# A two-of-eight mixture layer that computes only the two chosen experts of each token

**Trace summary.** One profiled execution on the slowest core, in us unless ns is written; L12 is line 12 of the kernel. 1 busy time (PEld: TensorE's weight loads), 2 busy tenths in 40 slices (PEclk: granted clock), 3 DMA queues, 4 the chain that ended last, 5 costly groups with the idle time before them and its releaser, 6 DMA issues. The chain is left out here.

```text
span 12160.6 us, 101544 instructions
## 1 busy us (share of the span) xinstructions
PE 9467.9 (78%) x29371; PEld 4724.5 (39%) x29371; DVE 9545.6 (78%) x10609; ACT 7575.7 (62%) x9119; POOL 5843.1 (48%) x2671
## 2 busy tenths in 40 slices
PE   4444589987878878877877877778878877877999
PEld 3322357753333323333333333333333333334776
DVE  7766842219999999999999999999999999995222
ACT  1222233337777777777777777777777777774333
POOL 0000000007677677677677677677677677672000
PEclk7666689999989998999988989998998999988999
DMA  1000000007777777787777777787777777773000
GB/s 51 0 0 0 0 0 0 0 12 271 264 273 257 264 270 260 265 271 264 262 268 263 266 266 266 266 268 265 264 265 266 264 270 262 267 270 109 0 0 14
DMA packets 690914, 2237.67 MB, mean 184 GB/s; under 512 B 106361, under 2 KB 150586, under 8 KB 690538
## 3 DMA queue, kind: packets, MB, share of 16 engines
q1 hardware_dynamic: 690538, 2233.44, 54.5%
HBM read 2216.37 MB, written 16.78 MB: 184 GB/s over the span
## 5 line engine op out<-in xcount | busy, mean ns | idle before, releaser
L1545 POOL TENSOR_TENSOR arena<-arena 128x1024 f32<-128x1024 f32 x2048 | 5063.0, 2475 | 2348.6 <-DVE arena L1672 1882.6
L1334 PE MATMUL psum<-arena,ident 128*128 128x512 f32 x8192 | 4464.3, 671 | 1216.8 <-POOL arena L1545 1209.5
L1672 DVE TENSOR_TENSOR_SCAN arena<-arena,psum 128x1024 f32<-128x1024 f32 x2048 | 4681.7, 2286 | 264.5 <-DVE psum L1662 10.7
L1334 PEld LDWEIGHTS psum<-arena,ident 128*128 128x128 f32 x8192 | 1589.9, 208 | 3754.1 <-POOL arena L1545 2172.3
L1460 ACT ACTIVATE psum<-arena 128x1024 f32<-128x1024 f32 x2048 | 2091.6, 1022 | 1329.3 <-DVE arena L1672 1326.5
L1662 DVE TENSOR_TENSOR psum<-arena,psum 128x1024 f32<-128x1024 f32 x2048 | 2483.7, 1213 | 174.7 <-ACT psum L1460 174.5
L1453 ACT ACTIVATE arena<-arena,m_col 128x1024 f32<-128x1024 f32 x2048 | 2326.1, 1139 | 4.5 <-POOL arena L1571 2.2
L884 ACT ACTIVATE arena<-psum,b 128x512 f32<-128x512 f32 x1024 | 700.9, 687 | 1110.2 <-PE psum L830 1107.8
L1553 POOL TENSOR_TENSOR arena<-arena,minus_one 128x8 f32<-128x8 f32 x88 | 17.9, 204 | 2819.2 <-DVE arena L1642 2819.2
L792 DVE SCALAR_TENSOR_TENSOR arena<-psum,route,arena 128x128 f32<-128x128 f32 x1024 | 286.8, 344 | 1153.3 <-PE psum L840 1146.8
L840 PEld LDWEIGHTS psum<-arena 128*128 128x128 f32 x8192 | 985.8, 198 | 164.2 <-issue 105.3
(11 more groups left out here) (197 smaller groups left out, 8414.5 us busy)
## 6 DMA issues: line engine op xcount, KB each, us to landing
arena<-bc_rows SPq DMA_DIRECT2D x4096, 512.0 KB, 5.1
arena<-tap_rows SPq DMA_DIRECT2D x64, 512.0 KB, 5.3
bc_rows<-arena SPq DMA_DIRECT2D x64, 128.0 KB, 1.9
arena<-in_L_attn_fw_in_W_dram SPq DMA_DIRECT2D x36, 128.0 KB, 6.0
arena<-in_L_attn_bw_in_W_dram SPq DMA_DIRECT2D x36, 128.0 KB, 5.9
x<-in_L_attn_x_dram SPq DMA_DIRECT2D x8, 512.0 KB, 7.2
arena<-in_L_ffn_w_dram SPq DMA_DIRECT2D x2, 2048.0 KB, 8.9
tap_rows<-arena SPq DMA_DIRECT2D x8, 512.0 KB, 3.2
```

The costliest lines, as they stand in the source:

```text
L1334: last = nc.tensor.matmul(y_bank[:, cols[g]], ident[:, :], prod[:, q % BUFS, cols[g]], start=False, stop=(s == STATE - 1))
L1545: pool.tensor_tensor(prod[:, q % BUFS, :], state[:, q % BUFS, :], c_all[:, q % C_BUFS, :], ALU.mult).then_inc(multiplied, 1)
L1672: nc.vector.tensor_tensor_scan(state[:, q % BUFS, along], decay[:, along], driven[:, along], 0.0, ALU.mult, ALU.add).then_inc(scanned, 1)
```

**Timings so far.**

- time, median of 3: 12158.88 us
- profiled execution's own time: 12162.64 us
- its span: 12160.6 us
- busy over the span: PE, DVE, ACT, POOL: 78%, 78%, 62%, 48%
- phase moe1, from the last merge of Mamba to its last multiply: about 1057 us
- largest group on PE in the expert phases: 8192 weight-and-multiply pairs of 128 by 128 (L840), 989.6 us

**Computes.**

```python
def _L1_ffn_ref(x, gate_w, gate_b, w1, b1, w2, b2):      # E = 8, K = 2, H = 512
    weights = softmax(x @ gate_w + gate_b)
    top_w, top_idx = jax.lax.top_k(weights, K)
    top_w = top_w / jnp.sum(top_w, axis=-1, keepdims=True)
    out = jnp.zeros_like(x)
    for e in range(E):
        w_e = jnp.sum(jnp.where(top_idx == e, top_w, 0.0), axis=-1)
        h = gelu(x @ w1[e] + b1[e])                       # 128 -> 512, the exact gelu
        y = h @ w2[e] + b2[e]                             # 512 -> 128
        out = out + w_e[..., None] * y
    return out

x = x + 0.5 * ffn(ln(x))
x = x + rwkv(ln(x))
x = x + 0.5 * ffn(ln(x))
x = x + 0.5 * _L1_ffn_ref(ln(x), ...)                     # phase moe0
x = x + mamba(ln(x))
x = x + 0.5 * _L1_ffn_ref(ln(x), ...)                     # phase moe1
```

**Patch.** Both expert phases are rewritten. All 64 token tiles are normalised and routed at once, with chosen experts, counts and target rows computed on VectorE. GpSimd writes each normalised row twice, once for each chosen expert, by indirect transfers (128 of them, of 128 rows each) into buffers in device memory, in which every expert's rows begin at a multiple of 128. The tokens form 4 chunks, each with a buffer of 39 tiles, so there are 156 tiles of 128 rows whatever the routing. PE and VectorE read each tile's expert into a register and slice the weights by it. A tile is turned, multiplied by w1, given its bias, passed through gelu, turned in four blocks, multiplied by w2 and stored. Then 128 indirect transfers gather two rows for each token, and VectorE adds them into x by their weights. The loops over sequences are unrolled. The core of the diff, with the lines that it adds:

```diff
+        CHUNKS = 4
+        TOKEN_TILES = B * TILES
+        CHUNK_TOKENS = TOKEN_TILES // CHUNKS
+        GROUP = 3
+        CHUNK_GROUPS = 13
+        CHUNK_SLOTS = GROUP * CHUNK_GROUPS
+        assert 2 * CHUNK_TOKENS * P + EXPERTS * (P - 1) < (CHUNK_SLOTS + 1) * P
+        GROUPS = CHUNKS * CHUNK_GROUPS
+        SLOT_TILES = CHUNKS * CHUNK_SLOTS
+        GW = GROUP * C
+        UP_LEAD = 3
+        XS_BUFS = 5
+        FETCH = 8
+        FETCHES = 2 * TOKEN_TILES // FETCH
+        FETCH_RING = TOKEN_TILES // FETCH
...
+        def moe_sync(sp, call):
+            base, tiles_done = call * GROUPS, call * SLOT_TILES
+            def load_rows(g):
+                c = g // CHUNK_GROUPS
+                if g % CHUNK_GROUPS == 0:
+                    sp.wait_ge(rows_sorted[c], 32 * CHUNK_TOKENS * (call + 1))
+                if base + g >= XS_BUFS:
+                    sp.wait_ge(xs_turned, base + g - XS_BUFS + 1)
+                at = g % CHUNK_GROUPS * GROUP * P
+                sp.dma_start(xs_in[:, (base + g) % XS_BUFS, :].rearrange("p (t c) -> p t c", c=C),
+                             sorted_rows[c][at:at + GROUP * P, :].rearrange("(t p) c -> p t c", p=P)).then_inc(xs_loaded[(base + g) % XS_BUFS], 16)
+            def store_rows(g):
+                sp.wait_ge(y_ready, base + g + 1)
+                at = g % CHUNK_GROUPS * GROUP * P
+                sp.dma_start(expert_rows[g // CHUNK_GROUPS][at:at + GROUP * P, :].rearrange("(t p) c -> p t c", p=P),
+                             y_out[:, g % 2, :].rearrange("p (t c) -> p t c", c=C)).then_inc(y_stored[g % 2], 16)
+            if call == 0:
+                sp.wait_ge(zero_made, 1)
+                for c in range(CHUNKS):
+                    sp.dma_start(sorted_rows[c].rearrange("(t p) c -> p t c", p=P),
+                                 zero_row[:, :].unsqueeze(1).to_broadcast([P, CHUNK_SLOTS, C])).then_inc(rows_zeroed, 16)
+            sp.wait_ge(phase_done, moe_phase_index(call))
+            if call == 1:
+                moe_experts_sync(sp)
+            sp.dma_start(b2_row[:, :].rearrange("o (e h) -> o e h", e=EXPERTS)[:, :, 0:C],
+                         a["L1_ffn_b2"].rearrange("(o e) c -> o e c", o=1)).then_inc(b2_loaded, 16)
+            for g in range(XS_BUFS):
+                load_rows(g)
+            for g in range(GROUPS):
+                store_rows(g)
+                if g + XS_BUFS < GROUPS:
+                    load_rows(g + XS_BUFS)
...
+            if call == 0:
+                pool.wait_ge(rows_zeroed, 16 * CHUNKS)
+            pool.wait_ge(moe_xn_ready, (call + 1) * B)
+            pool.wait_ge(slots_ready, call + 1)
+            for t in range(TOKEN_TILES):
+                for k in range(2):
+                    pool.indirect_dma_start(sorted_rows[t // CHUNK_TOKENS], bass.IndirectOffsetOnAxis(slot_index[:, k, t:t + 1].bitcast(U32), 0),
+                                            x_norm[:, t, :], None).then_inc(rows_sorted[t // CHUNK_TOKENS], 16)
+            for c in range(CHUNKS):
+                pool.wait_ge(rows_sorted[c], 32 * CHUNK_TOKENS * (call + 1))
+            for n in range(FETCHES):
+                t = n * FETCH // 2
+                if t % CHUNK_TOKENS == 0:
+                    last = (t // CHUNK_TOKENS + 1) * CHUNK_GROUPS - 1
+                    for g in (last - 1, last):
+                        pool.wait_ge(y_stored[g % 2], 16 * (call * GROUPS // 2 + g // 2 + 1))
+                if n >= FETCH_RING:
+                    pool.wait_ge(combined, call * FETCHES + n - FETCH_RING + 1)
+                for m in range(FETCH):
+                    pool.indirect_dma_start(x_norm[:, (n * FETCH + m) % TOKEN_TILES, :], None, expert_rows[t // CHUNK_TOKENS],
+                                            bass.IndirectOffsetOnAxis(slot_index[:, m % 2, t + m // 2:t + m // 2 + 1].bitcast(U32), 0)
+                                            ).then_inc(fetched[n % FETCH_RING], 16)
+        MOE_STEPS = 34 + FETCHES
...
         def moe_vector(dve, call):
...
+            for i in range(B):
+                for j in range(i * TILES, (i + 1) * TILES):
+                    step = nc.vector.bn_stats(e_stats[:, j, :], x[:, j, :])
+                step.then_inc(e_stats_ready, 1)
+                if i >= 1:
+                    aggregate(i - 1)
+            aggregate(B - 1)
...
+                dve.wait_ge(moe_const, MOE_CONSTANTS)
...
+            link(pick(first_pick, prob[:, :, :], top_first[:, :]))
+            link(nc.vector.scalar_tensor_tensor(prob[:, :, :], first_pick[:, :, :], -2.0, prob[:, :, :], ALU.mult, ALU.add))
+            link(pick(second_pick, prob[:, :, :], top_second[:, :]))
+            nc.vector.tensor_tensor(picked[:, :, :], first_pick[:, :, :], second_pick[:, :, :], ALU.add).then_inc(picked_ready, 1)
+            link(nc.vector.tensor_tensor(r_sum[:, :], top_first[:, :], top_second[:, :], ALU.add))
+            link(nc.vector.reciprocal(r_max[:, :], r_sum[:, :]))
+            nc.vector.scalar_tensor_tensor(share[:, 0, :], top_first[:, :], 0.5, r_max[:, :], ALU.mult, ALU.mult)
+            link(nc.vector.scalar_tensor_tensor(share[:, 1, :], top_second[:, :], 0.5, r_max[:, :], ALU.mult, ALU.mult))
+            dve.wait_ge(counted, call + 1)
+            per_chunk = dict(c=CHUNKS, e=EXPERTS)
+            link(nc.vector.tensor_copy(counts[:, :, :].rearrange("p (c e) t -> p c e t", **per_chunk),
+                                       bank[1][:, :].rearrange("p (c t e) -> p c e t", **per_chunk)))
...
+            nc.vector.tensor_copy(slot_index[:, :, :].bitcast(I32), slot_sum[:, :, :]).then_inc(slots_ready, 1)
...
+            nc.vector.tensor_scalar(expert_at[:, :].bitcast(I32), expert_sum[:, :], float(HID), None, ALU.mult).then_inc(table_ready, 1)
+            base, tiles_done = call * GROUPS, call * SLOT_TILES
+            dve.wait_ge(table_ready, call + 1)
+            dve.wait_ge(b1_copied, (call + 1) * EXPERTS)
+            def turned_rows(g):
+                dve.wait_ge(xs_turned, base + g + 1)
+                nc.vector.tensor_copy(xs_T[:, g % 2, :], bank[0][:, 0:GW]).then_inc(xsT_ready, 1)
+            def add_bias(t):
+                at = dve.value_load(expert_at[0:1, t:t + 1].bitcast(I32), min_val=0, max_val=(EXPERTS - 1) * HID)
+                up_bank = bank[1 + t % UP_LEAD]
+                dve.wait_ge(up_ready, tiles_done + t + 1)
+                nc.vector.tensor_tensor(up_bank[:, :], up_bank[:, :], b1_rows[:, bass.ds(at, HID)], ALU.add).then_inc(biased, 1)
+            def expert_out(g):
+                dve.wait_ge(expert_ready, base + g + 1)
+                if g >= 2:
+                    dve.wait_ge(y_stored[g % 2], 16 * ((call * GROUPS + g) // 2))
+                nc.vector.tensor_copy(y_out[:, g % 2, :], bank[6 + g % 2][:, 0:GW]).then_inc(y_ready, 1)
+            for g in range(2):
+                turned_rows(g)
+            for t in range(UP_LEAD):
+                add_bias(t)
+            for t in range(SLOT_TILES):
+                g, k = divmod(t, GROUP)
+                if k == 1 and g + 2 < GROUPS:
+                    turned_rows(g + 2)
+                if t + UP_LEAD < SLOT_TILES:
+                    add_bias(t + UP_LEAD)
+                if k == 1 and g >= 1:
+                    expert_out(g - 1)
+            expert_out(GROUPS - 1)
+            for n in range(FETCHES):
+                dve.wait_ge(fetched[n % FETCH_RING], 16 * FETCH * (2 * call + n // FETCH_RING + 1))
+                for k in range(2):
+                    for m in range(FETCH // 2):
+                        t = n * FETCH // 2 + m
+                        step = nc.vector.scalar_tensor_tensor(x[:, t, :], x_norm[:, (2 * t + k) % TOKEN_TILES, :], share[:, k, t:t + 1],
+                                                              x[:, t, :], ALU.mult, ALU.add)
+                    if k == 0:
+                        link(step)
+                step.then_inc(combined, 1)
+            dve.wait_ge(combined, (call + 1) * FETCHES)
+            assert link.steps == MOE_STEPS, link.steps
...
         def moe_tensor(pe, call):
+            base, tiles_done = call * GROUPS, call * SLOT_TILES
...
+                pe.wait_ge(moe_const, MOE_CONSTANTS)
+            pe.wait_ge(phase_done, moe_phase_index(call))
+            for e in range(EXPERTS):
+                for k in range(HCH):
+                    last = nc.tensor.matmul(bank[e][:, k * P:(k + 1) * P], b1[:, e, k:k + 1].to_broadcast([P, P]), ident[:, :],
+                                            start=True, stop=True)
+                last.then_inc(b1_spread, 1)
+            def turn_norm(i):
+                pe.wait_ge(moe_xn_ready, call * B + i + 1)
+                if i == 0:
+                    pe.wait_ge(b1_copied, (call + 1) * EXPERTS)
+                for h in range(2):
+                    if i >= 1:
+                        pe.wait_ge(xnT_ready, call * 2 * B + 2 * i - 1 + h)
+                    for j in range(4):
```

(264 more changed lines are left out.)

126 lines of the change are left out of this document (60 added, 66 removed).

**Effect.** New time over old: 0.9435, so faster.

The kernel after takes 11471.17 us, the median of 3 runs (11467.7 to 11472.77), against 12158.88 us. The ratio is 0.9435, 95% interval 0.9417 to 0.9454: 688 us less.

What follows compares the result with a forecast made beforehand. PE was taken to bound the expert phases; one call was summed as 120 + 47 + 448 + 94 + 95 = 804 us instead of 1057. Two calls save about 506 us, giving 11640 us, range 11350 to 12000.

Steps and rivals of the forecast that it cites:

- Tiles on PE: Expert tile loop: one up, five 128-column multiplies and five turns take 2.87 us a tile, 448 us for 156 tiles.
- VectorE and ScalarE stay below PE: Expert tiles: ScalarE with two passes of about 0.69 us and VectorE with one and two thirds more stay below PE.
- The register load ahead of each tile: Before each expert tile: one pass of the 0.69 us kind, partly hidden, 0.6 us a tile, 94 us in all.
- Routing first: Start of an expert call: routing all tokens takes 120 us until the first scatter, 55 us of it gate multiplies.
- Scatters before the first tile: Before the tile loop: 32 indirect transfers at an estimated 1.5 us, 47 us; later scatters hide behind PE.
- The tail: After the last tile: 64 gathers, 95 us, as VectorE combines only after its loop and the ring holds half the fetches.
- The phase before: Old expert phases: moe1 takes 1057 us, moe0 taken as alike, 2114 us at stake; Mamba between them untouched.
- Slower instead: Expert calls: tiles of 5 us and transfers of 3 us, 1188 us a call, kernel about 12420 us; chance of slower 0.08.

**Why the time came out as predicted, and which term missed.**

The kernel fell by 688 us, and the main cause is shown: fewer multiplies on the engine that set the phase's time. Before, PE was busy 1008 of 1047 us of an expert phase. After, it is busy 551 of 713 us, and the phase is 334 us shorter (the second 345). Cutting the kernel before to two experts, with no rows moved, gave 1257 us; adding 48 tiles to each call of the new kernel made its tile loop 2.91 us longer for each, the PE work of a tile and nothing else.

- **Tiles on PE.** Forecast: 2.87 us a tile, 448 us a call. Measured: 2.91 us, and 458 us for the loop with its filling. That the two lie so near is in part luck, as the parts missed both ways: the forecast had 0.94 us of up, 0.97 of down, 0.24 of bias and 0.72 of turns, from busy times that overlap, and from start to start they took 0.86, 1.00, 0.41 and 0.64. Only up and down are the old work, 1.86 of 2.91 us. That VectorE and ScalarE stay below PE held: they were busy 162 and 170 of the 458 us.
- **The register load ahead of each tile.** This is the step that failed. The forecast allowed 0.6 us a tile, 94 us a call, since no row priced it. It costs nothing visible: the tile loop took 448.0 us from first to last down multiply with the loads, and 448.0 us with constants in their place. 2 x 94 = 188 us more than the truth was in the sum for this, and the forecast of 11640 us lay 169 us too high; the other terms of a call missed by 1 to 10 us each and nearly cancel. The Trainium skill, "Advanced Engine Details and Errata", section "Sequencer and Instruction Queues", says that engine instructions are queued and that other ones can be read while a control instruction executes; that agrees with a load which runs ahead of PE, and the tiles of 2.80 us without a gap show the effect, though not the queue itself.
- **Routing first.** Forecast 120 us until the first scatter, measured 121. That it fits so well is luck, since only 55 of the 120 us were worked out and the rest was taken. The 128 gate multiplies, put at 55 us, took 67: each took 0.52 us, as PE ran there at a granted clock of 0.50, against 0.35 in the mean of the kernel before (45 us a call, from start to start), so 22 us are the price of the lower clock. Turns between them took 13 us, the statistics and bias rows 15 us and the chain of VectorE 26 us.
- **Scatters before the first tile.** Forecast 47 us, measured 45. An indirect transfer of 128 rows occupies GpSimd for 0.96 us with a gap of 0.30, below the 1.5 us assumed; the landing and the first load of rows make up the difference. The rest of the scatters hid behind PE.
- **The tail.** Forecast 95 us for 64 gathers after the last tile, measured 88. That half the gathers must wait until VectorE leaves the tile loop, because the buffers for gathered rows hold only half of them, was right: with half of VectorE's adds moved into the loop the tail fell to 48 us and the kernel to 11385.75 us.
- **The phase before.** Both calls were taken at 1057 us; the first took 1047.5. Mamba, taken as untouched, was 10 us shorter, which is no effect of the change.
- **Slower instead.** The feared way needed tiles of 5 us and transfers of 3 us; they took 2.91 and about 1.25 us.

Where the rest of the cut went: with two experts and no rows moved a call takes 416 us, in which PE is busy for 345; the new phase takes 713 us with PE busy for 551. So of the 297 us between the two, 206 are more work on PE and 91 are more time in which it stands still. The standing still is 162 us in the new phase, 133 of them in the first scatters and the tail (45 + 88 us). The work, roughly: 28 tiles are padding beyond the 128 full ones (28 x 2.91 = 81 us), the turns of those 128 cost 0.64 each (82 us), their bias 0.41 (52 us, where the old kernel has 16), and the gate multiplies 23 us more. That is 222 us against 206. The account is rough: the kernel with two experts ran at a mean granted clock of 0.86, the tile loop at 0.99, so the same up multiplies took longer there.

**What to carry to other kernels.**

Price a sparse rewrite by the tile of the engine that sets the pace (real work, turns, bias, padding), and then add every stretch in which that engine must stand still for rows to be moved: here 133 of 713 us. Look for the consumer that comes last in program order: a ring that it alone frees keeps the next transfers out, however early their data is ready, and its adds may fit into the slack of the main loop. An expert's offset read into a register for each tile cost nothing here, in a loop in which PE was busy for 457 of 458 us; what it costs in a loop that leaves PE waiting wasn't measured.

**What the runs showed of the hardware.**

An indirect transfer of 128 rows of 512 bytes held GpSimd for 0.94 us (gather) or 0.96 us (scatter), with 0.30 us to the next, the same beside a full PE as alone. Issue to landing was 2.5 and 2.2 us in the median, from the view of DMA issues:

```profile
sorted_rows<-arena POOLq DMA_INDIRECT x256, 2.2
arena<-expert_rows,arena POOLq DMA_INDIRECT x256, 2.5
```

The Trainium skill, "DMA: Bandwidth & Descriptors", section "Anatomy of one DMA — SWDGE (gpsimd) path", puts a transfer from GpSimd at about 2.0 us and a part that grows with its bytes; for 64 KB that is an estimate of 2.15 us. The 2.2 us of the scatter agree, and the gather is somewhat above.

TensorE's clock stayed low in a stretch that the profile calls full: in the 80 us of gate multiplies of moe1, of 8 columns each, with some turns between, PE shows as busy for 79.7 us at a granted clock of 0.50, its 1.2 GHz level. Just before, it was 1.00 over 7 us of bias multiplies (6.72 us busy), and 0.84 over the next 7 us, in which PE was busy for 1.10. It was back at 1.00 (2.4 GHz) ten microseconds into the tile loop.

```profile
10742.00:10749.00 7.00, 6.72 (x61) 6.53 (x59) 7.00 (x48) 4.42 (x8) 2.78 (x7) 1.00 0.89 311
10749.00:10756.00 7.00, 1.10 (x8) 0.86 (x8) 7.00 (x59) 7.00 (x19) 5.97 (x9) 0.84 1.03 288
10916.00:10926.00 10.00, 10.00 (x61) 7.30 (x60) 3.27 (x5) 4.29 (x8) 7.56 (x9) 1.00 0.15 51
```

The pause before the gates isn't needed for this. In the kernel before, the same multiplies follow up multiplies of 512 columns without a gap, and in one sequence of moe1 the clock fell in the middle of them, from 0.99 to 0.50, with PE busy all the time:

```profile
11368.00:11370.40 2.40, 2.40 (x17) 2.25 (x15) 0.00 (x0) 2.02 (x3) 0.00 (x0) 0.99 0.00 0
11370.50:11374.50 4.00, 4.00 (x16) 3.83 (x16) 0.00 (x0) 0.00 (x0) 0.00 (x0) 0.50 0.00 0
```

There each took 0.32 us before the fall and 0.52 after it. The Trainium skill, "TensorE: Matmul & The Clock Gate", section "What's actually happening", says that the throttle is the default state and activity releases it. The 80 us here did not release it, so the granted clock has to be read beside the busy share.

Stretches of code that no edit touched moved by more than the runs of one kernel differ (5 us for the kernel after): Mamba took 8406 to 8429 us in the traces of six different kernels, with PE busy for 6650 us in the shortest and 6724 us in the longest. What sets this wasn't found, and an effect of under 25 us in this kernel has to be read in its own stretch.
